# Another order of each engine's pieces in a fused attention and expert stage, with every chunk normalised ahead of it

## The chip, the cores and the metric

The kernel is one program on one core of a Trainium2 chip. It drives five engines, each with an instruction stream of its own: PE (TensorE, matrix products), DVE (VectorE), ACT (ScalarE), POOL (GpSimd) and SP (SyncE, which only starts transfers). They meet by semaphores alone. The metric is the time of one execution in microseconds (us). Matmuls here are in fp32 (two passes per product) or in a rounded fp32 form (one pass).

## What is computed

Two layers run over x of 32 sequences, 64 positions and 128 features, with a context of the same shape. Layer 0 is cross attention with 16 heads of 8, then eight experts of which each row takes two, and one shared expert; layer 1 is an mLSTM cross attention and 32 experts. The change lies in layer 0:

```python
def _L0_xattn_ref(Q, K, V, W_q, b_q, W_k, b_k, W_v, b_v, W_o, b_o):
    q, k, v = Q @ W_q.T + b_q, K @ W_k.T + b_k, V @ W_v.T + b_v   # split in 16 heads of 8
    scores = jnp.einsum('bhqd,bhkd->bhqk', q, k) / jnp.sqrt(jnp.float32(d_k))
    attn = jax.nn.softmax(scores, axis=-1)
    out = jnp.einsum('bhqk,bhkd->bhqd', attn, v)
    return out.transpose(0, 2, 1, 3).reshape(B, S, H * d_k) @ W_o.T + b_o

# L0 ffn, on the layer norm of x after the attention was added
scores = jax.nn.softmax(xf @ gate_w.T, axis=-1)
_, idx = lax.top_k(scores + gate_b, 2)             # rw: the two chosen scores, else 0
h = jax.nn.silu((xf @ w1 + b1) * (xf @ w3 + b3))   # per expert, 176 hidden columns
y = sum over experts of rw * (h @ w2 + b2), and the shared expert
```

## The kernel before

The 2048 rows are 16 tiles of 128 rows, in four chunks of four tiles (512 rows). The fused stage computes the attention of a chunk while it computes the experts of an earlier one. All its work is dealt out to slots, numbered s. `SLOTS` is 13: a chunk's attention takes thirteen slots, three for each tile (index j) and one more, and its experts have 13 tiles of 128 hidden columns, one to a slot. Tile n of the experts is computed in slot s = n + `FIRST`, with `FIRST` 19. So slots 0 to 18 hold attention alone, slots 19 to 51 both, and slots 52 to 70 experts alone; the last tile's remaining pieces follow.

The order is written out by hand, once for each engine (`fused_pool` L364, `fused_dve` L440, `fused_act` L621, `fused_pe` L748), and each engine takes its pieces strictly in that order. The pieces of the attention, for tile j and half h of the heads: `scores` (PE, L797), `softmax` (DVE, row maximum L453 and subtraction L457), `exps` (ACT, L637), `turn` (PE transposes, L810), `copy_turned` (ACT, L643), `weighted` (PE, L825), and once per tile `normalise` (DVE, L469 and L470). Per chunk there are `project` (PE, key and query products, L770 and L772), copies of keys and queries (ACT), `spread_keys` (DVE, L446), `values` (PE, twice, L784), `spread_values`, `turn_output` (L833), `outputs` (L839). The scores have one pair of PSUM banks, 6 and 7, so that a half's scores wait for the previous half's subtraction.

The experts' loop, per tile n: `spread_routing` (PE, L867, tile n-1), `up_and_gate` (PE, six passes, L873 to L875), `down` (PE, L901, tile n-2), `up` (ACT, L675), `gated` (DVE, L543), `activate` (ACT, L666 and L668), `weigh` (DVE, L534), `hidden` (POOL, L392). The gate product of a tile waits for `gated` of the tile before, the up product for its `up`.

Between the two lies `routed_at`: the chunk's output is added to x (`add`, L477), layer norm statistics are taken (`ln_variance`, L334 to L342), POOL takes the root (`ln_root`, L347), DVE scales (`ln_scale`, L356), PE transposes (`ln_turn`, L761), ACT copies, PE makes the logits (`score_experts`, L850), DVE routes (`route`, L492 to L512), PE turns the routing. The same layer norm pieces stand ahead of the attention: chunk 0's before the slots, those of chunks 1 to 3 in slots 0 to 8 (`ln_ahead_at`), with their `ln_scale` on DVE. Behind the experts `finished_at` does them for the next layer. The experts' weights are split in a high and a low part in slots 4 to 16 (`split_high` L651 on ACT, `split_low` L380 on POOL).

Each engine's list runs: its piece of attention, a call of `slot()` (which does `step`: the experts' pieces, then the layer norm and routing pieces), the next piece of attention, and so on. Thus the softmax of a half stands on DVE next to the scores that it needs, and turn, copy and weighted product of one half follow each other closely.

## Time and profile before

| | us |
|---|---|
| median of 3 runs | 569.06 (568.64 to 569.47) |
| the profiled execution | 569.59 |
| its span, first to last instruction | 567.7 |

| engine | busy us | share of the span |
|---|---|---|
| PE | 365.5 | 64% |
| DVE | 274.3 | 48% |
| POOL | 212.9 | 38% |
| ACT | 190.6 | 34% |

The profile is of one execution. Its page cuts the span in 40 slices with the busy share of each engine; further views group instructions by line, list them in order of time, say what ended an idle stretch, and sum the busy time in chosen stretches. The granted clock is the clock that TensorE was let run at, 1.00 for 2.4 GHz and 0.50 for 1.2 GHz. In the timeline a row is a run of equal instructions: start, length, engine, line, what is written and read, their count, and in brackets the idle time before with what ended it. A matmul's end is modelled, so successive rows of PE overlap a little; the distance of starts says more.

### The profile page before, as it was taken

What the parts mean: (1) busy time and instruction counts of PE and PEld (TensorE: products, weight loads), DVE (VectorE), ACT (ScalarE), POOL (GpSimd) and SP (SyncE); (2) the same over time, 40 slices, a digit from 0 to 9 for tenths busy, and PEclk for the clock granted to TensorE, in tenths of its full rate; (3) what the DMA queues carried; (4) which work ended last, traced back from release to release, by engine and by line L of the source; (5) the groups of instructions that cost most, each with busy time, mean ns of one, the idle gap of its engine ahead of it and who ended that gap; (6) DMA issues with size and microseconds to landing.
All of it is one profiled execution on the core that took longest, in us unless ns stands there. A gap on an engine that the chain in (4) does not pass through costs nothing.

```text
span 567.7 us, 7133 instructions
## 1 busy us (share of the span) xinstructions
PE 365.5 (64%) x2542; PEld 246.4 (43%) x2542; DVE 274.3 (48%) x772; ACT 190.6 (34%) x329; POOL 212.9 (38%) x216
## 2 busy tenths in 40 slices
PE   2667858998889987998889818666171243345400
PEld 1344645675556654665555204445160243345400
DVE  5564466567557666646665210455748501000203
ACT  1223433655466654566566232221010021001000
POOL 2033231324233232335345440222410277888770
PEclk9755665999989988999999765555555668666755
DMA  6940000000000000009000200000020123333346
GB/s 176 344 170 1 0 2 2 0 1 1 1 2 1 1 0 2 0 2 369 2 0 1 79 10 2 2 0 0 0 74 2 30 65 47 47 47 46 34 37 222
DMA packets 20695, 25.83 MB, mean 46 GB/s; under 512 B 6514, under 2 KB 16082, under 8 KB 20276
## 3 DMA queue, kind: packets, MB, share of 16 engines
q1 hardware_dynamic: 12792, 18.48, 9.7%
q0 software_dynamic: 6144, 4.72, 6.1%
q10 hardware_dynamic: 1728, 2.23, 1.2%
q8 instruction: 18, 0.29, 0.2%
q14 instruction: 13, 0.11, 0.1%
HBM read 18.52 MB, written 6.77 MB: 45 GB/s over the span
## 4 chain that ended last, share of the span: by engine, by line
PE 32%; DVE 26%; POOL 15%; issue 12%; ACT 10%; DMA 5%; SPq 0%; ACTq 0%; DVEq 0%; POOLq 0%
POOL sums L1355 8%; POOL slots L1345 5%; PE ps L901 4%; PE ps L1157 3%; DVE prob L457 3%; ACT up_a L675 3%; DVE smax L453 3%; PE ps L873 3%; PE ps L875 3%; PE ps L874 2%; ACT hact L666 2%; DVE zbuf L543 2%; DVE xn L356 2%; PE ps L1182 2%; PE ps L797 2%
## 5 line engine op out<-in xcount | busy, mean ns | idle before, releaser
L392 POOL TENSOR_TENSOR hT<-hact,hbuf 128x512 f32<-128x512 f32 x52 | 66.2, 1274 | 135.0 <-ACT hact L668 114.2
L543 DVE SCALAR_TENSOR_TENSOR zbuf<-ps,b_sb,up_a 128x512 f32<-128x512 f32 x52 | 39.0, 750 | 64.5 <-ACT up_a L675 61.7
L901 PE MATMUL ps<-hT,wexp_sb 128*128 128x512 f32 x104 | 56.1, 622 | 2.2 <-POOL hT L392 2.2
L873 PE MATMUL ps<-xh,wh 128*128 128x512 f32 x104 | 54.0, 519 | 1.1 <-ACT up_a L675 1.1
L637 ACT ACTIVATE prob<-prob 128x512 f32<-128x512 f32 x32 | 20.2, 631 | 98.7 <-DVE prob L457 98.7
L1345 POOL DMA_INDIRECT slots<-slot_rows,slot_row x32 | 30.9, 967 | 42.1 <-DMA slot_rows<-gsel 32.6
L875 PE MATMUL ps<-xh,wl 128*128 128x512 f32 x104 | 43.6, 419 | 0.0
L874 PE MATMUL ps<-xl,wh 128*128 128x512 f32 x104 | 43.5, 419 | 0.0
L534 DVE SCALAR_TENSOR_TENSOR hbuf<-zbuf,ps 128x512 f32<-128x512 f32 x52 | 35.5, 684 | 9.2 <-PE ps L867 6.7
L1457 DVE TENSOR_TENSOR zbuf<-hact,ps 96x512 f32<-96x512 f32 x8 | 5.5, 683 | 69.9 <-PE ps L1545 69.9
L666 ACT ACTIVATE hact<-zbuf 128x512 f32<-128x512 f32 x52 | 32.5, 624 | 17.1 <-DVE zbuf L543 17.0
L1536 PE MATMUL ps<-ident_sb,slots 128*128 128x128 f32 x32 | 8.0, 398 | 46.0 <-DMA slots<-slot_rows,slot_row 46.0
L675 ACT ACTIVATE up_a<-ps,b_sb 128x512 f32<-128x512 f32 x52 | 35.0, 672 | 2.6 <-PE ps L875 2.6
L668 ACT ACTIVATE hact<-hact 128x512 f32<-128x512 f32 x52 | 32.8, 631 | 1.7
L1490 ACT ACTIVATE up_a<-ps 128x512 f32<-128x512 f32 x8 | 4.8, 597 | 84.3 <-PE ps L1536 84.3
L453 DVE TENSOR_REDUCE smax<-ps 128x8 f32<-128x512 f32 x32 | 21.9, 685 | 19.2 <-PE ps L797 19.0
L347 POOL TENSOR_TENSOR ln_rstd<-ln_var,minus_half 128x4 f32<-128x4 f32 x12 | 12.4, 1033 | 49.4 <-DVE ln_var L342 49.3
L825 PE MATMUL ps<-vbd,probT 128*64 128x18 f32 x512 | 24.7, 233 | 9.1 <-ACT probT L643 8.6
L797 PE MATMUL ps<-kbd,qT 32*64 32x256 f32 x256 | 26.1, 484 | 4.9 <-DVE prob L457 3.3
L825 PEld LDWEIGHTS ps<-vbd,probT 128*64 128x64 f32 x512 | 21.4, 164 | 17.2 <-ACT probT L643 11.2
L1157 PE MATMUL ps<-by_query,by_key 6*128 (+1 forms) x32 | 19.4, 709 | 12.8 <-ACT by_key L1129 12.8
L1355 POOL DMA_INDIRECT sums<-y_early,slot_row x16 | 25.2, 1576 | 5.5 <-issue 4.6
(215 smaller groups left out, 754.8 us busy)
## 6 DMA issues: line engine op xcount, KB each, us to landing
wexp_sb<-in_wexp SPq DMA_DIRECT2D x1, 5120.0 KB, 16.2
wexp_sb<-in_wexp SPq DMA_DIRECT2D x1, 2496.0 KB, 10.5
sums<-zeros SPq DMA_DIRECT2D x2, 1088.0 KB, 8.0
wl_raw<-in_wexp SPq DMA_DIRECT2D x1, 1664.0 KB, 7.5
x_sb<-in_x SPq DMA_DIRECT2D x4, 256.0 KB, 5.7
ctxT_sb<-in_ctxT ACTq DMA_DIRECT2D x4, 256.0 KB, 6.9
ctx_tok<-in_ctx SPq DMA_DIRECT2D x1, 1024.0 KB
slot_rows<-rows_all SPq DMA_DIRECT2D x4, 256.0 KB, 2.3
```

What stands on the lines that cost most here:

```text
L392: pool.tensor_tensor(hT[:, n % 2, :], hact[:, n % 2, :], hbuf[:, n % 2, :], ALU.mult).then_inc(h_ready, 1)
L453: st.step(dve.tensor_reduce(mx, sc, AX.X, ALU.max))
L543: dve.scalar_tensor_tensor(zbuf[:, n % 2, :], ps[:, GATE, :], w["b3"][:, k:k + 1], up_a[:, n % 2, :], ALU.add, ALU.mult).then_inc(z_ready, 1)
L666: act.activation(hact[:, n % 2, :], zbuf[:, n % 2, :], ACT.Tanh, scale=0.5).then_inc(tanh_done, 1)
L675: act.activation(up_a[:, n % 2, :], ps[:, UP, :], ACT.Identity, bias=w["b1"][:, k:k + 1]).then_inc(up_ready, 1)
L825: last = pe.matmul(ps[S * b2:S * b2 + S, WEIGHED, hp * W:(hp + 1) * W], probT[:, h, q, S * b2:S * b2 + S], vbd[:, 2 * j + b2, hp, :, :], s ...
L873: pe.matmul(o, high, xh[:, cols], start=True, stop=False, skip_group_check=True)
L874: pe.matmul(o, high, xl[:, cols], start=False, stop=False, skip_group_check=True)
L875: return pe.matmul(o, low, xh[:, cols], start=False, stop=True, skip_group_check=True)
L901: pe.matmul(ps[:, DOWN, :], w["wexp0"][:, k, 2 * P:3 * P], hT[:, n % 2, :], start=False, stop=(k == HT - 1), skip_group_check=True).then_i ...
L1345: pool.indirect_dma_start(slots[:, e, :], None, slot_rows, bass.IndirectOffsetOnAxis(ap=slot_row[:, e:e + 1], axis=0)).then_inc(gathered[n ...
L1355: pool.indirect_dma_start(sums[e % ACCS], bass.IndirectOffsetOnAxis(ap=slot_row[:, e:e + 1], axis=0), y_of(n)[:, j, :], None, compute_op=A ...
```

## The change

The slot stays, and so does nearly all that is computed; the order inside and between slots is another, and some pieces change engine.

- Each engine's list becomes one loop over s with `finish` (layer norm, routing), `attend` (attention, a function of chunk and slot in it), the experts' pieces, and on DVE `attend_late` (`normalise`). `scores` and `softmax` of a half stand in one slot, `exps` in the next, `turn` and `copy_turned` and `weighted` in the ones behind. PE's slot begins with the attention, then come the experts' pieces, then `finish`.
- The second half's scores take the pair of banks 1 and 2 (`UP`, `GATE`) as long as the experts haven't begun (`score_banks`).
- The layer norm of all four chunks is worked out before slot 0: statistics on DVE, roots and the scaling of chunks 1 to 3 on POOL; `add_bo` for all chunks stands there too. PE's and ACT's parts for chunks 2 and 3 lie in slots 0 to 2. `ln_scale` of the two later layer norms moves from DVE to POOL as well.
- `spread_values` of the second half moves from DVE to ACT.
- The routing pieces start at index 3 of the following thirteen slots instead of 0, and stand further apart; `route` is cut in two, `route` and `choose`, in two slots.
- `FIRST` is 21 instead of 19, the weights' split begins in slot 6 instead of 4. So slots 0 to 20 hold attention alone, 21 to 51 both, 52 to 72 experts alone.

The diff, cut to its core (what the removed main loops of the engines did is in the listing above):

```diff
         DOWN, UP, GATE, SHARED = 0, 1, 2, 3
         EXPERT_TILES = CHUNKS * HT
         SLOTS = 3 * TPC + 1
-        FIRST = SLOTS + 6
+        FIRST = SLOTS + 8
         DOWN_LAG = 2
         STEPS = EXPERT_TILES + DOWN_LAG
         LAST_SLOT = FIRST + STEPS + 4
-        W_FROM = 4
+        W_FROM = 6
         wh = wh_all[:, :, 0:2 * P]
 
...
+        def score_banks(c, j, hf):
+
+            return UP if hf and SLOTS * c + 3 * j + hf + 2 < FIRST else K_BANK
+
+        def score_halves_before(m, bank):
+
+            return max([i + 1 for i in range(m) if score_banks(i // 8, i % 8 // 2, i % 2) == bank], default=0)
...
+        def xn_place(L, c):
+            return c % 2 if L is A else int(L is Bf)
+
+        def ln_scale(eng, L, c):
+            eng.wait_ge(L.ln_rstd_ready, c + 1)
+            eng.wait_ge(L.turned, max(c - (L is A), 0))
+            if L is A:
+                eng.wait_ge(L.xn_ready, c)
+            if L is not A:
+                eng.wait_ge(A.turned, CHUNKS)
             for j in range(TPC):
                 i = c * TPC + j
-                last = dve.tensor_scalar(xn[:, L is Bf, j, :], x[:, i, :], ln_mv[:, i, 0:1], ln_rstd[:, i:i + 1],
+                last = eng.tensor_scalar(xn[:, xn_place(L, c), j, :], x[:, i, :], ln_mv[:, i, 0:1], ln_rstd[:, i:i + 1],
...
-                    ln_root(pool, A, c)
-                if i == 1:
-                    add_bo(c)
+                if s % SLOTS == 2 and s // SLOTS + 1 < CHUNKS:
+                    double_context(s // SLOTS + 1)
                 c, i = routed_at(s)
-                if i == 0:
+                if i == 3:
                     ln_root(pool, Bf, c)
-                if i == 2:
+                    ln_scale(pool, Bf, c)
+                if i == 5:
                     split_x(c)
                 c, t = finished_at(n)
-                if t == 1:
+                if t == 2:
                     ln_root(pool, C, c)
...
             ln_root(pool, A, 0)
             loaded_for(pool, "proj")
             double_context(0)
+            for c in range(1, CHUNKS):
+                ln_root(pool, A, c)
+                ln_scale(pool, A, c)
             loaded_for(pool, "attn")
-            add_bo(0)
             for c in range(CHUNKS):
...
-                    slot()
-                    slot()
-                slot()
-            for s in range(SLOTS * CHUNKS, LAST_SLOT):
...
+            def finish(s, n):
+                c, i = routed_at(s)
+                if i == 3:
+                    add(c)
+                    ln_variance(dve, Bf, c)
+                if i == 6:
+                    centre_logits(c)
+                if i == 7:
+                    route(c)
+                if i == 8:
+                    choose(c)
+                if i == 9:
+                    copy_routing(c)
+                c, t = finished_at(n)
+                if t == 2:
+                    add_experts(c)
+                    ln_variance(dve, C, c)
+
+            def attend(c, q):
+                j, i = divmod(q, 3)
+                if c < CHUNKS and j < TPC and i < 2:
+                    softmax(c, j, i)
+                if q == SLOTS - 1 and c + 1 < CHUNKS:
+                    spread_keys(c + 1)
+
+            def attend_late(c, q):
+                if q % 3 == 1 and q > 1 and c < CHUNKS:
+                    normalise(c, q // 3 - 1)
+                if q == 0 and 0 < c <= CHUNKS:
+                    normalise(c - 1, TPC - 1)
+
             def step(s, n):
+                finish(s, n)
+                attend(*divmod(s, SLOTS))
                 if 1 <= n <= EXPERT_TILES:
                     dve.wait_ge(z_ready, n)
                     weigh(n - 1)
                 if 0 <= n < EXPERT_TILES:
                     gated(n)
-                c, i = ln_ahead_at(s)
-                if i == 0:
-                    dve.wait_ge(load_x[c], 16)
-                    ln_variance(dve, A, c)
-                if i == 1:
-                    ln_scale(dve, A, c)
...
-            ln_variance(dve, A, 0)
+
+            for c in range(2):
+                dve.wait_ge(load_x[c], 16)
+                ln_variance(dve, A, c)
             ln_scale(dve, A, 0)
+            for c in range(2, CHUNKS):
+                dve.wait_ge(load_x[c], 16)
+                ln_variance(dve, A, c)
             loaded_for(dve, "proj")
             spread_keys(0)
-            softmax(0, 0, 0)
-            spread_values(0)
...
-                c, i = ln_ahead_at(s)
-                if i == 2:
-                    ln_copy(act, A, c)
+                if s in (1, 2):
+                    ln_copy(act, A, s + 1)
...
+            def attend(c, q):
+                j, i = divmod(q, 3)
+                if c < CHUNKS and i == 0 and j > 0:
+                    copy_turned(c, j - 1, 1)
+                if c < CHUNKS and q == 0:
+                    spread_values(c, 0)
+                if c < CHUNKS and i == 1:
+                    exps(c, j, 0)
+                if q == 1:
+                    if c < CHUNKS:
+                        spread_values(c, 1)
+                    if 0 < c <= CHUNKS:
+                        copy_output(c - 1)
+                if c < CHUNKS and i == 2:
+                    exps(c, j, 1)
+                    copy_turned(c, j, 0)
+                if c + 1 < CHUNKS and q == SLOTS - 2:
+                    copy_keys(c + 1)
+                if c + 1 < CHUNKS and q == SLOTS - 1:
+                    copy_queries(c + 1)
+
+            def step(s, n):
+                if 1 <= n <= EXPERT_TILES:
+                    activate(n - 1)
+                finish(s, n)
+                attend(*divmod(s, SLOTS))
+                if 0 <= n < EXPERT_TILES:
+                    up(n)
+
             ln_copy(act, A, 0)
...
+                bank = score_banks(c, j, hf)
+                if j == 0:
                     pe.wait_ge(qT_ready, c + 1)
                     pe.wait_ge(kbd_ready, c + 1)
-                else:
-                    pe.wait_ge(centred, half_of(c, j, hf))
+                pe.wait_ge(centred, score_halves_before(half_of(c, j, hf), bank))
                 for i in (2 * hf, 2 * hf + 1):
                     for b2 in range(2):
                         b = 2 * j + b2
-                        last = pe.matmul(ps[S * b2:S * b2 + S, K_BANK + i % 2, 0:4 * S],
+                        last = pe.matmul(ps[S * b2:S * b2 + S, bank + i % 2, 0:4 * S],
                                          qT[32 * i:32 * i + 32, b * S:b * S + S],
                                          kbd[32 * i:32 * i + 32, :, b * S:b * S + S], start=True, stop=True)
...
+                    pe.wait_ge(centred, score_halves_before(half_of(CHUNKS, 0, 0), UP))
                 if k == 0:
...
+            def attend(c, q):
+                j, i = divmod(q, 3)
+                if c < CHUNKS and j < TPC and i < 2:
+                    scores(c, j, i)
+                if c < CHUNKS and j > 0 and i == 0:
+                    turn(c, j - 1, 1)
+                    weighted(c, j - 1, 0)
+                if c < CHUNKS and j > 0 and i == 1:
+                    weighted(c, j - 1, 1)
+                if q == 0 and 0 < c <= CHUNKS:
+                    weighted(c - 1, TPC - 1, 1)
+                if q < 2 and c < CHUNKS:
+                    values(c, q)
+                if q == 1 and 0 < c <= CHUNKS:
+                    turn_output(c - 1)
+                if q == 2 and 0 < c <= CHUNKS:
+                    outputs(c - 1)
+                if c < CHUNKS and i == 2:
+                    turn(c, j, 0)
+                if q == SLOTS - 2 and c + 1 < CHUNKS:
+                    project(c + 1)
+
+            def finish(s, n):
+                if s in (0, 1):
+                    ln_turn(A, s + 2)
+                c, i = routed_at(s)
+                if i == 4:
+                    ln_turn(Bf, c)
+                if i == 5:
+                    score_experts(c)
+                if i == 8:
+                    turn_routing(c)
+                c, t = finished_at(n)
+                if t == 1:
+                    turn_y(c)
+                if t == 3:
+                    ln_turn(C, c)
+                if n == STEPS + 1:
+                    for c in range(CHUNKS - 1):
+                        gate_products(c)
+
             def step(s, n):
+                attend(*divmod(s, SLOTS))
                 if 1 <= n <= EXPERT_TILES:
                     spread_routing(n - 1)
                 if 0 <= n < EXPERT_TILES:
                     up_and_gate(n)
                 if DOWN_LAG <= n < EXPERT_TILES + DOWN_LAG:
                     down(n - DOWN_LAG)
-                c, i = ln_ahead_at(s)
-                if i == 2:
-                    ln_turn(A, c)
-                c, i = routed_at(s)
...
+                finish(s, n)
+
             ln_turn(A, 0)
             loaded_for(pe, "proj")
             project(0)
-            scores(0, 0, 0)
```

## Rows read from the trace of the kernel before

**Rows 1.** The page's slices: PE busy and granted clock, in tenths, 14.2 us each.

```profile
PE   2667858998889987998889818666171243345400
...
PEclk9755665999989988999999765555555668666755
```

**Rows 2.** Windows: stretch, length, then each engine's busy us (instructions), PEclk, DMA share, GB/s.

```profile
16.00:94.00 78.00, 54.97 (x436) 35.69 (x436) 43.36 (x133) 25.07 (x52) 20.75 (x25) 0.60 0.26 89
94.00:253.00 159.00, 144.30 (x962) 95.25 (x959) 99.82 (x245) 90.26 (x158) 48.57 (x40) 0.93 0.00 1
253.00:311.40 58.40, 52.42 (x204) 32.88 (x203) 36.85 (x92) 36.66 (x61) 26.48 (x22) 1.00 0.22 90
```

**Rows 3.** L873's instructions, and PE timeline (start us, length us): spreads opening two slots.

```profile
L873 PE MATMUL ps<-xh,wh x104: 389/522/988, 94.2 to 309.7; 128*128 128x512 f32 x104
...
253.38 0.38 PE L867 MATMUL ps<-rw3T,sel_sb 96*128 96x512 bf16 x1
...
311.39 0.38 PE L867 MATMUL ps<-rw3T,sel_sb 96*128 96x512 bf16 x1
```

**Rows 4.** Timeline of all engines, one attention group of three slots before any expert tile.

```profile
33.13 1.13 PE L797 MATMUL ps<-kbd,qT 32*64 32x256 f32 x8
...
38.27 2.11 DVE L356 TENSOR_SCALAR xn<-x_sb,ln_mv,ln_rstd 128x128 f32<-128x128 f32 x4 [0.65 <-POOL ln_rstd L347]
...
43.88 1.13 PE L797 MATMUL ps<-kbd,qT 32*64 32x256 f32 x8
```

**Rows 5.** PE timeline at the lower clock: weighted, key product, values, logits.

```profile
28.41 1.05 PE L825 MATMUL ps<-vbd,probT 128*64 128x18 f32 x16
...
54.45 2.07 PE L770 MATMUL ps<-ctxT_sb,wkT_sb 128*128 128x512 f32 x2
...
64.46 2.07 PE L784 MATMUL ps<-wvT_sb,ctxdup 128*128 128x128 f32 x8
...
82.82 1.87 PE L850 MATMUL ps<-gwT_sb,xnT_all 128*128 128x8 f32 x8
```

**Rows 6.** PE timeline at the upper clock: spread, spread, scores, spread.

```profile
172.67 0.38 PE L867 MATMUL ps<-rw3T,sel_sb 96*128 96x512 bf16 x1
...
175.59 0.38 PE L867 MATMUL ps<-rw3T,sel_sb 96*128 96x512 bf16 x1
...
178.16 0.66 PE L797 MATMUL ps<-kbd,qT 32*64 32x256 f32 x8
...
179.91 0.39 PE L867 MATMUL ps<-rw3T,sel_sb 96*128 96x512 bf16 x1
```

**Rows 7.** ACT timeline, late expert slots: two successive copies of the up product.

```profile
308.22 0.67 ACT L675 ACTIVATE up_a<-ps,b_sb 128x512 f32<-128x512 f32 x1
...
310.91 0.67 ACT L675 ACTIVATE up_a<-ps,b_sb 128x512 f32<-128x512 f32 x1
```

**Rows 8.** DVE timeline: first operation of the routing, and the one after its last.

```profile
148.77 0.18 DVE L492 TENSOR_REDUCE lsum<-logit 128x4 f32<-128x32 f32 x1
...
152.42 0.68 DVE L453 TENSOR_REDUCE smax<-ps 128x8 f32<-128x512 f32 x1
```

**Rows 9.** A POOL scalar operation on a 128x128 tile, by tile; DVE's four of ln_scale, timeline.

```profile
L1306 POOL TENSOR_SCALAR diag_big<-ident_sb x1: 579/579/579, 322.8 to 322.8; 128x128 f32<-128x128 f32 x1
...
290.25 1.10 DVE L356 TENSOR_SCALAR xn<-x_sb,ln_mv,ln_rstd 128x128 f32<-128x128 f32 x4
```

**Rows 10.** PE timeline: the first scores.

```profile
16.25 0.66 PE L797 MATMUL ps<-kbd,qT 32*64 32x256 f32 x8 [1.43 <-DVE kbd L446]
```

**Rows 11.** Windows, columns as in rows 2: attention alone; experts alone.

```profile
24.00:54.00 30.00, 21.30 (x174) 13.16 (x168) 18.04 (x55) 9.58 (x20) 11.04 (x13) 0.50 0.39 124
...
289.00:311.00 22.00, 21.31 (x79) 13.01 (x78) 12.44 (x20) 15.29 (x26) 10.20 (x8) 1.00 0.00 1
```

**Rows 12.** Timeline behind the last expert tile: ln_scale on DVE, then PE's transposes of it.

```profile
322.32 1.12 DVE L356 TENSOR_SCALAR xn<-x_sb,ln_mv,ln_rstd 128x128 f32<-128x128 f32 x4 [1.12 <-POOL ln_rstd L347]
...
325.45 0.66 PE L761 MATMUL ps<-ident_sb,xn 128*128 128x128 f32 x4
```

More of the change, by code:

```diff
@@ L310, in routed_at @@
             c, i = divmod(s - SLOTS, SLOTS)
-            return (c, i) if 0 <= c < CHUNKS and i < 6 else (None, None)
+            return (c, i) if 0 <= c < CHUNKS else (None, None)
         def finished_at(n):
@@ L419, in fused_pool @@
             double_context(0)
+            for c in range(1, CHUNKS):
+                ln_root(pool, A, c)
+                ln_scale(pool, A, c)
             loaded_for(pool, "attn")
-            add_bo(0)
             for c in range(CHUNKS):
-                for j in range(TPC):
-                    slot()
-                    if j == 1 and c + 1 < CHUNKS:
-                        double_context(c + 1)
-                    slot()
-                    slot()
-                slot()
-            for s in range(SLOTS * CHUNKS, LAST_SLOT):
-                slot()
+                add_bo(c)
+            for s in range(LAST_SLOT):
+                step(s, s - FIRST)
         def vbd_block(bank, half):
@@ L458, in softmax @@
                                   ALU.subtract).then_inc(centred, 1)
-            def spread_values(c):
-                dve.wait_ge(v_proj, 2 * c + 2)
-                for half in range(2):
-                    last = dve.tensor_copy(*vbd_block(1, half))
-                last.then_inc(v_ready, 1)
             def normalise(c, j):
@@ L630, in spread_values @@
                 for half in range(2):
-                    last = act.activation(*vbd_block(0, half), ACT.Copy)
-                last.then_inc(v_ready_act, 1)
+                    last = act.activation(*vbd_block(h, half), ACT.Copy)
+                last.then_inc(v_ready, 1)
             def exps(c, j, hf):
@@ L744, in fused_act @@
-            for s in range(SLOTS * CHUNKS, LAST_SLOT):
-                slot()
+            copy_keys(0)
+            copy_queries(0)
+            ln_copy(act, A, 1)
+            for s in range(LAST_SLOT):
+                step(s, s - FIRST)
             copy_gates(CHUNKS - 1)
@@ L760, in ln_turn @@
                 for j in range(TPC):
-                    last = pe.transpose(ps[:, SHARED, j * P:(j + 1) * P], xn[:, L is Bf, j, :], ident[:, :])
+                    last = pe.transpose(ps[:, SHARED, j * P:(j + 1) * P], xn[:, xn_place(L, c), j, :], ident[:, :])
                 last.then_inc(L.turned, 1)
@@ L949, in fused_pe @@
             project(0)
-            scores(0, 0, 0)
-            values(0, 0)
-            values(0, 1)
-            scores(0, 0, 1)
-            for c in range(CHUNKS):
-                for j in range(TPC):
-                    if j + 1 < TPC:
-                        scores(c, j + 1, 0)
-                    elif c + 1 < CHUNKS:
-                        project(c + 1)
-                    if j == 0 and c > 0:
-                        outputs(c - 1)
-                    slot()
-                    turn(c, j, 0)
-                    slot()
-                    if j + 1 < TPC:
-                        scores(c, j + 1, 1)
-                    elif c + 1 < CHUNKS:
-                        scores(c + 1, 0, 0)
-                    turn(c, j, 1)
-                    weighted(c, j, 0)
-                    slot()
-                    weighted(c, j, 1)
-                if c + 1 < CHUNKS:
-                    scores(c + 1, 0, 1)
-                    values(c + 1, 0)
-                slot()
-                turn_output(c)
-                if c + 1 < CHUNKS:
-                    values(c + 1, 1)
-            outputs(CHUNKS - 1)
-            for s in range(SLOTS * CHUNKS, LAST_SLOT):
-                slot()
+            ln_turn(A, 1)
+            for s in range(LAST_SLOT):
+                step(s, s - FIRST)
             gate_products(CHUNKS - 1)
```

137 lines of the change are left out of this document (19 added, 118 removed).

## The prediction

> **What bounds the kernel now.** I began with the page's slices [rows 1]. PE's digits are 7 to 9 up to the 23rd slice, and the clock digits are 5 and 6 in slices 3 to 7, then mostly 9. So two regimes follow each other in the fused stage, and the third part of the span (mLSTM, 32 experts) isn't touched. Next I cut the stage by its slots. The first up product starts at 94.2 [rows 3], slot 19; the spread that opens slot 52 starts at 253.38 and the one of the last tile, slot 71, at 311.39 [rows 3]. That last start is my marker: what follows it is the same chain in both kernels. The first scores start at 16.25 [rows 10]. This gives
>
> - attention alone: 94.2 - 16.3 = 77.9 us, of it some 71 for slots 0 to 18 (3.7 a slot)
> - both: 253.4 - 94.2 = 159.2 us for 33 slots, 4.82 a slot
> - experts alone: 311.4 - 253.4 = 58.0 us for 19 slots, 3.05 a slot.
>
> The windows [rows 2] say what limits each. In the first, PE is busy 55.0 of 78, DVE 43.4, ACT 25.1, at a clock of 0.60: no engine is full, so the order is the limit. The group of three slots shows it: scores at 33.13 and the next tile's at 43.88 [rows 4], 10.75 us for three slots, while PE has two scores, two turns and two weighted products in it, 1.05 to 1.13 each at the lower clock [rows 4, 5], 6.5 in all. The rest is waiting for a softmax made in the same slot, and for `ln_scale` of the chunk ahead, 2.11 us at 38.27, which sits in DVE's list ahead of the next softmax [rows 4]. In the second window PE is busy 144.3 of 159 at 0.93: PE is nearly the bound there. In the third it is 52.4 of 58.4; late in it PE is busy 21.3 of 22 at 1.00 [rows 11].
>
> **The floor of a mixed slot.** Starts of PE rows that follow without idling give the demand at the upper clock. Spread to spread with one turn between is 2.92 (172.67 to 175.59); with scores, turn and weighted 4.32 (175.59 to 179.91), of it 1.75 from scores to spread [rows 6]. So one turn is about 0.45 to 0.6, the experts' own slot 2.46, the trio 1.75. A chunk of thirteen slots then needs 13 x 2.46 = 32.0, eight trios less some overlap 13.4, and values, outputs, key and query products, layer norm turns, logits, routing, b2 and y turns, which I estimate at half of their lower clock rows (2.07 for a projection or for values, 1.87 for logits [rows 5]) as 8.8: together 54.2, or 4.17 a slot. The 4.82 of before is thus 0.65 above it, a part of which is the clock of 0.93.
>
> **The change part by part.** (a) *Start.* DVE takes the statistics of chunk 1 before it scales chunk 0; POOL then roots and scales beside `spread_keys`. One set of scalings is 1.10 on DVE when it runs alone and 2.11 beside POOL [rows 4, 9]; nearest for POOL is 0.58 for one 128x128 scalar operation [rows 9], 2.3 for four. All this lies before the scores that wait for `spread_keys` at 16.25 [rows 10]; I take +0.7, with 0 and +3 as ends. First scores at 17.
>
> (b) *Attention alone, 21 slots.* Softmax, exps, turn and weighted now lie a slot apart, the halves have their own banks, and the layer norm ahead is gone. What is late next is PE itself at the lower clock. Slots 0 to 2 with both values, two layer norm turns and their hand-overs through ACT: 6 us. Slots 3 to 10: 16 blocks of 1.09 = 17.4. Slots 11 to 15: eight blocks of 1.1, three of 2.0 (values twice, outputs), both projections 4.0 = 18.8. Slots 16 to 20 and the turn of 21: thirteen blocks and the logits, 16.1. So the first up product would start at 17 + 58.3 = 75.3 with the lower clock throughout. At the upper clock a chain binds instead: scores 0.66, the two softmax operations 1.4, exps 0.6, copy 0.6, turn 0.6, weighted 0.6 and hand-overs, about 4.7 for three slots; with the products of the chunk's end this gives 55. PE had 1.00 where it was 97% busy and 0.50 where it was busy 71% [rows 11]; at the lower clock it would be over 90% busy here, at the upper some 75%. So it may rise and fall, and I take the middle, 66: 28.2 earlier than 94.2. The weights' split (13 slots) and their loading end before slot 21, so they cost nothing; were they late, PE would wait in slot 21.
>
> The Trainium skill (TensorE: Matmul & The Clock Gate, Part 4: PE-mode transpose) says that transposes don't count as PE activity for the clock. That speaks against this part, where a third of the blocks are transposes; by it the figure would be the lower clock's. It is a rival below.
>
> (c) *Both, 31 slots.* PE's demand stays, its waits should shrink: softmax of a slot is used by PE two slots on. The largest loop left is ACT's `up`, `gated`, the two of `activate`, 2.69 from one to the next [rows 7], plus some 0.8 of attention work on ACT in a slot: 3.5, under 4.17. DVE's `route` was 3.65 in one piece (148.77 to 152.42) [rows 8] and is now in two slots; it sits ahead of softmax, but DVE has slack (99.8 of 159 [rows 2]). `ln_scale` on POOL waits for DVE's statistics with `hidden` of the next tile queued behind it; POOL is busy 48.6 of 159 [rows 2] and `down` uses `hidden` two slots later, so it hides unless slots are short. Bounds: 4.17 (the floor) and 4.82 (as now). I take 4.4, near the floor, since nothing but PE has a loop over 4: 31 x 4.4 = 136.4, against 159.2 for 33.
>
> (d) *Experts alone, 21 slots.* Two slots more move here, 2 x 2.5 = 5, but the routing of the last chunk is spread, and it lies here as before with 2.5 us slots, where the POOL root and scaling (3.3 us) do show. Before: 58.0 less 19 x 2.46 is 11.3 for turns, logits, outputs and stalls. Now 51.7 + 9.3 = 61, ends 58 and 64.
>
> (e) *Behind the marker.* The last `ln_scale` goes to POOL, 2.3 in place of the 1.12 at 322.32; PE starts its transposes only at 325.45, after gate products, so 2.0 us of cover hides it [rows 12]. Without that cover it costs 1.2. The same pieces are one slot later in lists that hold nothing else. I take +0.5, with 0 and +2.
>
> **The sum.** Marker at 66 + 136.4 + 61 = 263.4 instead of 311.4: -48.0; +0.5 behind it: -47.5. The profiled execution was 569.59, so 522.1; the median of the runs is 0.5 lower, so 521.5.
>
> **Rivals.**
> 1. *Attention alone stays at the lower clock* (the transposes' rule above, or any other reason): 75.3 in place of 66, so 521.5 + 9.3 = 530.8. For it: slices 3 to 7 at 5 and 6 [rows 1]. Against: the transposes among them were present in mixed slots as well, and those had 0.93 [rows 2]. Chance 0.15.
> 2. *The mixed slots don't get shorter*: waits of one in-order list for another take the old ones' place. 75.3 + 31 x 4.82 + 62 = 286.7, -24.7 at the marker, 544.8. For it: at four engines with one list each, any late piece holds up all. Against: no loop found above 4.17. Chance 0.13.
> 3. *Slower than before: the clock falls in the mixed slots.* There a slot costs about 1.7 times 4.17 at the lower clock (scores 1.13 [rows 4] against 0.66 [rows 6]), 7.1. If every mixed slot ran so: 31 x (7.1 - 4.4) = 84 more, 605. It decides from a mean of 5.95 a slot (48 / 31 above 4.4), that is over half of the slots at the lower clock, for which PE would have to idle often. Against: 0.93 now with more idling [rows 2]. Chance 0.05.
> 4. *It doesn't do what it says*: the new orders serialise at some hand-over (a bank, a layer norm piece that needs the same slot) and the time is about the same, 565 to 573. Chance 0.05.
>
> **How the numbers follow.** The forecast has 0.62. Its own range is from a floor slot and a mostly upper clock (58 + 130 + 60 = 248, so -63 and 506) to slow ends (72 + 143 + 64 = 279, -32 and 537.5). To hold the time 8 times in 10 I reach over rival 1 and towards rival 2: 506 to 543. Faster by over 0.2% (about what a measurement of this kernel can tell from no change) 0.92, within it 0.03, slower 0.05: rivals 1 and 2 are faster too, rival 4 is shared between the three.
>
> **What would show it.** First up product near 66 (75 with a clock of 0.5: rival 1); PE busy over 93% from there to the end of the mixed slots, 136 us long (150: rival 2; a clock under 0.8: rival 3); scores one tile apart 5 to 7 us, no DVE wait for a root before slot 0's end; the marker near 263, and then the same 256 us. I am wrong if PE idles in mixed slots for a list of DVE or ACT, or if POOL's scaling costs well over 0.6 for one tile.

## The result

The changed kernel took 547.53 us (median of 4 runs, 544.94 to 549.03), the kernel before 569.26 beside it: a ratio of 0.961 [0.957, 0.966]. It is faster, as forecast, but by 21.7 us and not by 47.5, and 547.5 lies outside the range of 506 to 543. The profiled execution took 549.03 with a span of 547.2, against 569.59 and 567.7. One execution of the runs below, the profiled one of e11, was over 1.5% above the fastest of its kernel, and neither its time nor its stretches are used.

The page's slices of the changed kernel, beside [rows 1] (here 13.7 us each): most digits of PE in slices 2 to 6 are up, the clock under them is not, and the clock has a 5 in slice 18, after the mixed slots, where it had none.

```profile
PE   2899799989998998798797357772341262444400
...
PEclk9756669999999999959798855555555666666755
```

The windows of the changed kernel, cut where the prediction cut (columns as in [rows 2]): attention alone, both, experts alone, the rest.

```profile
16.70:75.60 58.90, 53.39 (x424) 36.52 (x425) 29.05 (x70) 25.86 (x56) 28.78 (x36) 0.58 0.34 116
75.60:212.50 136.90, 128.47 (x941) 85.12 (x939) 92.52 (x235) 90.58 (x156) 58.58 (x54) 0.99 0.00 1
212.50:290.10 77.60, 67.12 (x228) 42.19 (x229) 37.44 (x90) 41.39 (x67) 35.21 (x32) 0.87 0.17 68
290.10:547.00 256.90, 110.99 (x940) 82.39 (x938) 84.72 (x263) 35.51 (x56) 116.52 (x126) 0.59 0.21 41
```

The cuts come from PE's timeline of the changed kernel: first scores, first up product, the spread that opens slot 52, and that of the last tile, the marker ([rows 10], [rows 3]).

```profile
16.70 0.66 PE L780 MATMUL ps<-kbd,qT 32*64 32x256 f32 x8 [0.57 <-issue]
...
75.60 0.78 PE L856 MATMUL ps<-xh,wh 128*128 128x512 f32 x1
...
212.53 0.39 PE L850 MATMUL ps<-rw3T,sel_sb 96*128 96x512 bf16 x1
...
290.10 0.38 PE L850 MATMUL ps<-rw3T,sel_sb 96*128 96x512 bf16 x1
```

| | before | forecast | after | after - forecast |
|---|---|---|---|---|
| first scores | 16.3 | 17 | 16.7 | -0.3 |
| first scores to first up product | 77.9 | 49 | 58.9 | +9.9 |
| both, 31 slots (before 33) | 159.2 | 136.4 | 136.9 | +0.5 |
| experts alone, 21 slots (before 19) | 58.0 | 61 | 77.6 | +16.6 |
| behind the marker | 256.3 | 256.8 | 257.1 | +0.3 |

Two terms missed, and they are 26.5 of the 27.0 between the forecast span (520.2) and this one. For experts alone the waits of the changed kernel, 212.5 to 290 (who waited for whom: us, times, longest), name the place. POOL's `hidden` waits 26.0 us for `hbuf`; in the same stretch of before that sum was 11.3 in 4 waits.

```profile
POOL hT L391 <- DVE hbuf L525: 26.0, 8, 4.4
...
PE ps L744 <- POOL xn L355: 5.7, 2, 3.0
```

POOL's waiting costs nothing by itself; what stands behind it does: PE waits 5.7 us for the scaled rows (`xn`). The timeline of the changed kernel shows the chain once, for the last chunk's first layer norm; it comes again at 262 for the third chunk's second.

```profile
222.11 0.68 DVE L465 TENSOR_TENSOR x_sb<-x_sb,ps 128x512 f32<-128x512 f32 x1
...
224.15 0.17 DVE L336 TENSOR_SCALAR ln_var<-ln_mv 128x4 f32<-128x4 f32 x1
224.26 0.69 DVE L525 SCALAR_TENSOR_TENSOR hbuf<-zbuf,ps 128x512 f32<-128x512 f32 x1
...
225.08 1.29 POOL L391 TENSOR_TENSOR hT<-hact,hbuf 128x512 f32<-128x512 f32 x1 [2.93 <-DVE hbuf L525]
...
226.34 1.03 POOL L341 TENSOR_TENSOR ln_rstd<-ln_var,minus_half 128x4 f32<-128x4 f32 x1
...
227.47 3.12 POOL L355 TENSOR_SCALAR xn<-x_sb,ln_mv,ln_rstd 128x128 f32<-128x128 f32 x4
...
230.65 0.66 PE L744 MATMUL ps<-ident_sb,xn 128*128 128x128 f32 x4 [2.98 <-POOL xn L355]
231.34 0.60 ACT L361 ACTIVATE xnT_all<-ps 128x512 f32<-128x512 f32 x1 [1.71 <-PE ps L744]
...
231.99 0.61 PE L850 MATMUL ps<-rw3T,sel_sb 96*128 96x512 bf16 x1 [0.69 <-ACT xnT_all L361]
```

Read it from the top. DVE's add and statistics now stand ahead of `weigh` in its step, so `hbuf` starts only behind them (224.26). POOL's `hidden` waits for it, and the root stands behind `hidden`: the variance was there at 224.32, the root starts at 226.34. Then four scalings take 3.12, and PE's turn starts at 230.65, 8.54 us after the start of the add ("add to turn" below). Since PE's list is in order, the 2.98 are lost; the next spread then waits for ACT's copy (0.69).

The same chain in the timeline of the kernel before:

```profile
255.93 0.68 DVE L477 TENSOR_TENSOR x_sb<-x_sb,ps 128x512 f32<-128x512 f32 x1
...
258.21 1.01 POOL L347 TENSOR_TENSOR ln_rstd<-ln_var,minus_half 128x4 f32<-128x4 f32 x1 [2.25 <-DVE ln_var L342]
...
259.19 1.29 POOL L392 TENSOR_TENSOR hT<-hact,hbuf 128x512 f32<-128x512 f32 x1
...
259.35 1.99 DVE L356 TENSOR_SCALAR xn<-x_sb,ln_mv,ln_rstd 128x128 f32<-128x128 f32 x4
...
262.07 0.63 PE L761 MATMUL ps<-ident_sb,xn 128*128 128x128 f32 x4 [0.41 <-DVE hbuf L534]
```

There add and statistics closed DVE's step, the root ran ahead of `hidden`, and add to turn was 6.14. In the changed kernel a stretch at the lower clock level (0.50, 1.2 GHz; 1.00 is 2.4) follows the idle time (windows of the changed kernel):

```profile
217.00:231.30 14.30, 11.00 (x46) 6.96 (x44) 7.31 (x18) 7.67 (x13) 8.67 (x9) 1.00 0.58 226
231.30:244.90 13.60, 12.40 (x31) 8.44 (x31) 4.99 (x16) 5.35 (x9) 4.30 (x4) 0.50 0.35 149
...
265.40:272.20 6.80, 5.61 (x13) 3.50 (x14) 1.44 (x2) 1.74 (x3) 2.96 (x3) 0.50 0.00 0
```

It is 20.4 us in all, with PE busy 18.0 of them; about half of that, 9 us, is what the clock took (an estimate: passes of the up product that follow each other start 0.43 us apart there, and 0.23 at the upper level). The spreads are 7.0, 6.9 and 4.7 us apart around the first and 7.1 and 4.6 around the second, where an undisturbed slot is 2.5.

### The profile page after: what moved, and what is told of

Read it like the earlier page. It is cut to its first block, busy times and chain, and to the rows that moved or that the text cites. A ratio compares the mean times of both kernels' runs of the same rounds, so it can differ in the third digit from the quotient of the medians.

```text
span 547.2 us, 7140 instructions
## 1 busy us (share of the span) xinstructions
PE 365.3 (67%) x2542; PEld 249.0 (46%) x2542; DVE 257.0 (47%) x720; ACT 197.1 (36%) x337; POOL 247.9 (45%) x260
## 4 chain that ended last, share of the span: by engine, by line
POOL 15%; PE 13%; DVE 10%; issue 5%; DMA 4%; ACT 3%; SPq 0%; ACTq 0%; DVEq 0%; POOLq 0%
POOL sums L1333 8%; POOL slots L1323 5%; PE ps L1135 3%; PE ps L1160 2%; DMA sums<-y_late,slot_row 1%; PE ps L986 1%; DMA sums_in<-sums 1%; DVE zbuf L534 1%; PE ps L1138 1%; PE ps L900 1%; ACT hact L648 1%; PE ps L901 1%; ACT up_a L657 1%; DMA fg_r<-gates 1%; PE ps L226 1%
## 5 line engine op out<-in xcount | busy, mean ns | idle before, releaser
L355 POOL TENSOR_SCALAR xn<-x_sb,ln_mv,ln_rstd 128x128 f32<-128x128 f32 x44 | 35.3, 814 | 1.2
L1333 POOL DMA_INDIRECT sums<-y_late,slot_row x16 | 24.9, 1558 | 7.0 <-issue 4.3
L744 PE MATMUL ps<-ident_sb,xn 128*128 128x128 f32 x48 | 10.4, 356 | 26.3 <-POOL xn L355 15.5
L1514 PEld LDWEIGHTS ps<-ident_sb,slots 128*128 128x128 f32 x32 | 5.4, 208 | 47.4 <-DMA slots<-slot_rows,slot_row 47.4
## 6 DMA issues: line engine op xcount, KB each, us to landing
wexp_sb<-in_wexp SPq DMA_DIRECT2D x1, 5120.0 KB, 16.3
```

The lines of the kernel that those rows point to most:

```text
L1333: pool.indirect_dma_start(sums[e % ACCS], bass.IndirectOffsetOnAxis(ap=slot_row[:, e:e + 1], axis=0), y_of(n)[:, j, :], None, compute_op=A ...
```

## The experiments

All kernels start from the changed one. The table holds the ratio to the kernel before on the same chip (where more than one run was made), and the stretches of the profiled execution, cut as above.

| | median us | ratio [95%] | first up at | both, per slot | experts alone | marker |
|---|---|---|---|---|---|---|
| before | 569.06 | 1 | 94.2 | 4.82 (33) | 58.0 (19) | 311.4 |
| changed | 547.53 | 0.961 [0.957, 0.966] | 75.6 | 4.42 (31) | 77.6 (21) | 290.1 |
| e1 scaling on DVE | 542.82 | 0.953 [0.949, 0.956] | 71.3 | 4.57 | 71.8 | 284.9 |
| e2 the same, late only | 541.32 (one run) | | 71.3 | 4.49 | 74.4 | 284.9 |
| e9 POOL's pieces first | 539.35 | 0.945 [0.942, 0.948] | 74.3 | 4.36 | 75.5 | 284.9 |
| e7 both | 530.99 | 0.932 [0.927, 0.937] | 71.4 | 4.34 | 68.4 | 274.4 |
| e8 e7, turn a slot later | 532.66 | 0.933 [0.929, 0.936] | 74.3 | 4.33 (30) | 70.8 (22) | 275.1 |
| e10 e7, ACT's copy first | 524.34 | 0.922 [0.915, 0.929] | 70.2 | 4.23 | 64.9 | 266.3 |
| e11 e7, all scaling on DVE | 529.23 | 0.929 [0.924, 0.934] | | | | |
| e12 e10 with e11 | 524.89 | 0.923 [0.918, 0.927] | 72.1 | 4.24 | 64.9 | 268.4 |
| e3 extra fp32 products | 543.13 | 0.955 [0.949, 0.961] | 74.1 | 4.41 | 73.9 | 284.8 |
| e5 extra transposes | 544.16 (one run) | | 73.7 | 4.42 | 73.9 | 284.5 |
| e6 extra bf16 products | 548.40 | 0.959 [0.955, 0.963] | 78.5 | 4.52 | 73.9 | 292.5 |
| e4 turns as products | 549.12 (one run) | | 73.6 | 4.50 | 77.6 | 290.7 |

A stretch is that of one execution, and it varies where the code is the same. Up to the first up product only e2 has the changed kernel's code as it is: 71.3 against 75.6. In the mixed slots e2 to e6 have it: 4.41 to 4.52 a slot, 136.8 to 140.1 us. In the experts' slots e3 to e6 have it: 73.9 three times, and 77.6 in e4 as in the changed kernel; the two values differ in how long the clock stays low behind the idle time. An edit shows in a stretch only beyond these.

### Is it POOL's scaling?

e1 gives the scaling of both later layer norms back to DVE, ahead of `weigh` in the slot after the statistics, and leaves every other order of the change.

```diff
 # POOL, at i == 3 and t == 2
 ln_root(pool, Bf, c)
-ln_scale(pool, Bf, c)
 # DVE, in finish
+if i == 4:
+    ln_scale(dve, Bf, c)
+if t == 3:
+    ln_scale(dve, C, c)
```

> The scaling of the two later layer norms goes back from POOL to DVE, one slot behind the statistics; all else is the changed kernel. Theory A (POOL's four scalings of 3.1 us hold up PE's layer norm turns in the short slots, 3.0 and 2.7 us of idling, and the clock falls to the lower level behind each for 13.7 and 6.8 us): slots 52 to 72 take 64 us in place of 77.6, the clock is at least 0.95 there, the time is about 534 us. Theory B (the routing pieces of the last chunk are too far apart or too late for slots of 2.5 us whoever scales): slots 52 to 72 still take over 73 us, time over 543.

e2 does that only for the last chunk's first layer norm and for the last two chunks' second.

> As the run before, but only for the pieces that fall in slots with experts alone (the last chunk's first of the two layer norms, the last two chunks' second); in the mixed slots POOL still scales. If the mixed slots hide POOL's scaling, this gives the same as all on DVE within 1.5 us, with 31 mixed slots at 4.42 each. If the mixed slots pay for it too, all on DVE is faster than this by more than 2 us.

e1 is 0.9 points faster (0.953 against 0.961), some 5 us. Its timeline:

```profile
226.86 1.01 POOL L341 TENSOR_TENSOR ln_rstd<-ln_var,minus_half 128x4 f32<-128x4 f32 x1
...
227.90 1.11 DVE L355 TENSOR_SCALAR xn<-x_sb,ln_mv,ln_rstd 128x128 f32<-128x128 f32 x4 [1.76 <-POOL ln_rstd L341]
...
229.76 0.63 PE L746 MATMUL ps<-ident_sb,xn 128*128 128x128 f32 x4 [1.57 <-DVE hbuf L523]
...
232.14 0.61 PE L852 MATMUL ps<-rw3T,sel_sb 96*128 96x512 bf16 x1 [1.75 <-ACT xnT_all L361]
```

The scaling takes 1.11 in place of 3.12, yet PE still idles 1.57, and DVE now idles 1.76 for a root that still stands behind `hidden`. Add (222.65) to turn is 7.11, not 6.14. So the slow scaling is a part, and the root's place may be another. In the experts' slots 71.8 is 2.1 under the least of the same code. e1's mixed slots are dearer than the changed kernel's (4.57, at a clock of 0.96 in place of 0.99); why isn't shown. e2 gives no more than e1, and its 74.4 lies within what the same code gives.

The first up product comes earlier in e1 only in part by the edit. Chunk 0's later layer norm lies in slots 16 and 17, ahead of that product, and PE waits for it in the changed kernel (timeline):

```profile
65.94 1.11 PE L744 MATMUL ps<-ident_sb,xn 128*128 128x128 f32 x4 [2.82 <-POOL xn L355]
```

In e1 that wait is 1.89. e2 leaves this place alone and has 71.3 as well, so most of the 4.3 us is variation.

### Is it the place of the root?

e9 leaves root and scaling on POOL, but puts them ahead of `hidden`. e7 is e1 with the root ahead of `hidden`.

```diff
 def step(s, n):      # POOL
+    if i == 3: ln_root(pool, Bf, c)     # e9: and ln_scale
+    if t == 2: ln_root(pool, C, c)      # e9: and ln_scale
     if 1 <= n <= EXPERT_TILES:
         hidden(n - 1)
```

> The changed kernel, scaling still on POOL, but root and scaling ahead of that slot's product for the experts in POOL's list. Order alone: if the root's place behind that product (which waits for DVE's weigh, which waits for the statistics) was the larger part of the loss, slots 52 to 72 take 70 to 73 us in place of 77.6 and the time is 539 to 542. If the engine of the scaling was the larger part (four of 0.79 us against four of 0.28), slots 52 to 72 take over 75 us and the time is over 544, since the product for the experts is now held up by 4 us.

> Scaling on DVE as in the first run, and POOL takes the root of a chunk before that slot's product for the experts instead of behind it. Where the root waited for that product (root at 226.9 though the statistics were there at 224.85), DVE's scaling, with the experts' pieces queued behind it, comes 1 to 2 us earlier. Expected: slots 52 to 72 in 67 us against 71.8, time 538 to 540. If the wait isn't the root's but that of the shared bank for ACT's copy, under 1.5 us changes.

The timeline of e7:

```profile
215.59 0.68 DVE L464 TENSOR_TENSOR x_sb<-x_sb,ps 128x512 f32<-128x512 f32 x1
...
217.88 1.01 POOL L341 TENSOR_TENSOR ln_rstd<-ln_var,minus_half 128x4 f32<-128x4 f32 x1 [2.25 <-DVE ln_var L336]
...
218.85 1.29 POOL L391 TENSOR_TENSOR hT<-hact,hbuf 128x512 f32<-128x512 f32 x1
219.01 1.99 DVE L355 TENSOR_SCALAR xn<-x_sb,ln_mv,ln_rstd 128x128 f32<-128x128 f32 x4
...
221.74 0.63 PE L747 MATMUL ps<-ident_sb,xn 128*128 128x128 f32 x4 [0.41 <-DVE hbuf L524]
...
223.48 0.58 ACT L361 ACTIVATE xnT_all<-ps 128x512 f32<-128x512 f32 x1
...
224.12 0.39 PE L853 MATMUL ps<-rw3T,sel_sb 96*128 96x512 bf16 x1 [1.75 <-ACT xnT_all L361]
```

The root starts 0.08 us after the variance, `hidden` follows at once, and add to turn is 6.15, what it was before. The ratio is 0.932: 2.9 points, 16.6 us, under the changed kernel. The experts' slots take 68.4 us and the mixed ones 134.6, both under anything that the same code as in the changed kernel gave. And the timeline of e9:

```profile
221.30 1.03 POOL L341 TENSOR_TENSOR ln_rstd<-ln_var,minus_half 128x4 f32<-128x4 f32 x1 [2.24 <-DVE ln_var L336]
...
222.43 3.12 POOL L355 TENSOR_SCALAR xn<-x_sb,ln_mv,ln_rstd 128x128 f32<-128x128 f32 x4
...
225.52 2.48 POOL L391 TENSOR_TENSOR hT<-hact,hbuf 128x512 f32<-128x512 f32 x2
226.83 2.07 PE L886 MATMUL ps<-hT,wexp_sb 128*128 128x512 f32 x2 [3.15 <-POOL hT L391]
```

Here the scaling holds up `hidden`, and PE idles 3.15 in front of a down product instead. Still the ratio improves, to 0.945. Order alone is worth 1.7 points, engine alone 0.9, both 2.9, about the sum within the intervals. Each alone leaves PE an idle stretch of 1.6 or 3.2 us in the experts' slots; with both it is 0.4 at the turn. Where e9 gains isn't shown: its profiled execution was the slowest of its four (543.98), and its 75.5 us of experts' slots lie within what the same code gives.

### What is late next?

In e7 it is ACT: the copy of the turned tile stands behind the next tile's two activations, and the spread waits 1.75 for it. e10 puts `ln_copy` ahead of `activate`. e8 instead moves everything from the turn on, of both layer norms, and the first expert tile one slot later.

```diff
 def step(s, n):      # e10, ACT
+    if i == 5: ln_copy(act, Bf, c)
+    if t == 4: ln_copy(act, C, c)
     if 1 <= n <= EXPERT_TILES:
         activate(n - 1)
```

> Root first and scaling on DVE (the kernel at 531), and ACT copies the turned layer norm out of the shared bank before the two activations of that slot instead of behind them. PE's next spread waits 1.75 us for that copy at 224.1. Expected: 1.3 us less in each of the three layer norm places in slots 52 to 72, 64.5 us there, time 527 to 529. If the activations then arrive late and hold up the loop of up, gated and activate by as much, no change.

> As the run before, and PE turns the two later layer norms one slot further behind the scaling, with all that follows one slot later and the first expert tile in slot 22. If the distance in slots is what the short slots lack, the 6.6 and 5.5 us slots shrink to under 4 each and the clock doesn't fall: slots 52 on take 62 to 65 us for 22 slots, and the extra slot costs 3, so the time is 536 to 539. If the distance isn't it, the time is 2 to 4 us above the run before.

The timeline of e10, then its windows (both, experts alone):

```profile
217.14 0.63 PE L750 MATMUL ps<-ident_sb,xn 128*128 128x128 f32 x4 [0.42 <-DVE hbuf L524]
...
217.81 0.60 ACT L361 ACTIVATE xnT_all<-ps 128x512 f32<-128x512 f32 x1 [1.42 <-PE ps L750]
...
218.46 0.39 PE L856 MATMUL ps<-rw3T,sel_sb 96*128 96x512 bf16 x1 [0.69 <-ACT xnT_all L361]
```

```profile
70.20:201.40 131.20, 128.06 (x941) 85.38 (x939) 97.28 (x251) 88.64 (x155) 45.86 (x38) 0.99 0.01 1
201.40:266.30 64.90, 59.09 (x228) 36.83 (x229) 40.80 (x98) 41.69 (x69) 29.04 (x24) 1.00 0.20 82
```

The wait is down to 0.69, the clock is 1.00 in all of the experts' slots, and a mixed slot costs 4.23, near the floor of 4.17. The ratio is 0.922 [0.915, 0.929], 524.34 us: with e12 the fastest kernel of the study, 23 us under the changed one. (The interval touches e7's, [0.927, 0.937]; the experts' slots, 64.9 in e10 and in e12 against 68.4, show the gain more clearly.) Of the 23.8 us at the marker 12.7 lie in the experts' slots, 5.7 in the mixed ones, and 5.4 ahead of the first up product, where the same code varies by 4.3. e8 gains nothing over e7 (0.933): its experts' slots had the clock of 1.00 as well, but there are 22 of them. Distance isn't what lacked; the order inside a slot is.

e11 takes the up-front scaling of chunks 1 to 3 off POOL too, and e12 adds e10's edit.

```diff
-ln_scale(pool, A, c)      # POOL, c = 1..3
+ln_scale(dve, A, c)       # DVE, between and after the variances
```

> Root first and scaling on DVE, and the scaling of chunks 1 to 3 ahead of the slots on DVE too, two of them behind the spreading of the keys. POOL's 10 us of scaling there go; in the changed kernel PE waited 4.0 us for it in slots 0 to 2 and in slot 17. Expected: scores of slot 3 at 22 to 23 us in place of 24.9, first up product 2 us earlier, time 529. If DVE's softmax of slot 0 then comes later by as much, no change.

> Both of the last two edits together. Expected: their sum, 524 to 528; first up product at 69, slots 52 to 72 in 64.5 us.

Neither differs from its partner without it (0.929 and 0.932; 0.923 and 0.922). Whether POOL or DVE does the up-front scaling makes no difference that shows.

### What holds the clock down in attention alone?

e3 adds one fp32 product of 512 columns to each of slots 3 to 20, into a bank that nobody uses then; e5 adds eight transposes of 128 columns instead; e6 two bf16 products of 512 columns, which fill 96 of the 128 rows, in slots 6 to 20. e4 adds nothing, but makes the `turn` of slots under 21 an ordinary product with the identity.

```diff
 attend(*divmod(s, SLOTS))          # PE
+if 3 <= s < FIRST:                 # e3
+    pe.matmul(ps[:, DOWN, :], ident[:, :], ctxT[:, 0:N], start=True, stop=True)
```

> Adds one product of 512 columns in fp32 that nothing reads to PE's list in each of the slots 3 to 20 of the changed kernel. Theory C (the clock stays at the lower level in the attention alone because the small products and transposes there keep little of the array streaming, though PE counts as busy for 90% of the time): the clock rises to 0.9 or more in 30 to 75 us and the first up product starts at 62 to 68 us, the whole is 7 to 12 us faster than the changed kernel. Theory D (the clock doesn't hang on what the products are): 18 products of 0.85 us at the lower clock come on top, first up product at 88 to 91 us, 13 to 15 us slower.

> In place of the extra fp32 product, eight extra transposes of 128 columns, about as long on PE, which nothing reads, in slots 3 to 20. If transposes don't count as activity (the rule of the Trainium skill, TensorE: Matmul & The Clock Gate, Part 4), the clock stays at 0.5 to 0.65 between 30 and 70 us and the first up product comes at 90 us or later. If they count as the product did (which gave 1.00 from 34 us on), the clock is at 1.00 from 35 to 45 us on and the first up product is at 70 to 77 us.

> Two extra products of 512 columns in bf16 that nothing reads in each of the slots 6 to 20, about 0.4 us a slot at the upper clock where the fp32 one took 0.9. If the clock rises as with the fp32 product, the useful work needs about 57 us after 17 and the fillers 7: first up product at 66 to 70, time 538 to 542. If it takes as long a product as before to raise the clock, 18 to 20 us more at the lower clock than at the upper: first up product at 80 to 84.

> In the slots before the experts, the transposes of the probabilities are written as ordinary fp32 products with the identity. If transposes are what keeps the clock low (they don't count as activity), the clock rises to 0.9 there and the first up product starts before 72 us. If not, the 13 turns cost about 1 us more each at the lower clock: first up product at 82 to 90 us.

The window from 35 to 70 us, in this order: the changed kernel, e2 (the same code there), e3, e5, e6.

```profile
35.00:70.00 35.00, 30.68 (x244) 21.48 (x248) 17.36 (x43) 16.48 (x35) 15.14 (x20) 0.60 0.02 5
```

```profile
35.00:70.00 35.00, 29.09 (x282) 20.31 (x278) 20.00 (x56) 17.14 (x36) 14.38 (x19) 0.74 0.01 4
```

```profile
35.00:70.00 35.00, 34.37 (x310) 19.46 (x308) 19.67 (x47) 18.56 (x40) 15.92 (x21) 1.00 0.01 5
```

```profile
35.00:70.00 35.00, 34.33 (x397) 26.95 (x397) 19.91 (x48) 18.53 (x41) 15.92 (x21) 1.00 0.03 12
```

```profile
35.00:70.00 35.00, 32.33 (x263) 19.36 (x261) 17.41 (x42) 16.21 (x34) 14.34 (x20) 0.74 0.02 5
```

With more fp32 work of either kind on PE the clock rose to its upper level by 35 us and stayed there over the window. Transposes did it as products did. e6 shows no such effect: its 0.74 is e2's value, which has no added work at all (the kernels without added work lie between 0.60 and 0.74).

e4 must be looked at earlier. The window from 27 to 47 us, the changed kernel and e4:

```profile
27.00:47.00 20.00, 20.00 (x164) 12.52 (x163) 9.83 (x19) 9.58 (x20) 7.07 (x11) 0.50 0.46 140
```

```profile
27.00:47.00 20.00, 18.27 (x247) 13.48 (x240) 12.55 (x24) 11.11 (x24) 8.47 (x12) 1.00 0.45 136
```

With the turns as products PE had the upper level throughout, where no kernel with transposes and no added work has more than 0.57. Behind it the clock fell, and it was 0.50 from 48 to 78 us, into the mixed slots; so the time is the same.

The Trainium skill (TensorE: Matmul & The Clock Gate, Part 4: PE-mode transpose) says that a transpose doesn't count as PE activity in the way a product does. By that rule e5 would look like the changed kernel, 0.60, and this trace doesn't agree. e4 between 27 and 47 us is as the rule would have it. The two experiments speak against each other, and what holds the clock down in attention alone stays open.

The extra work eats what the clock gives. The first up product is at 74.1 and 73.7. In e3 18 pieces lie in that, two of them of 1.9 to 2.0 us and the others of about 1.0, some 20 us; without them the same clock would put it near 54 (an estimate; no kernel here had the clock without the extra work). The whole gains 0.6 points in e3 (0.955 against 0.961), the intervals overlap, and in the profile 3.7 of its 5.3 us show in the experts' slots, where the edit does nothing. e6 brought the first up product to 78.5, later than without its products.

## Why the prediction was right or wrong

**Direction and part (e): right. Part (c): the number right, one of its reasons not.** 31 mixed slots took 136.9 where 31 x 4.4 = 136.4 was forecast, with PE busy 128.5 of them at 0.99. No loop of another engine binds there, and e10's 4.23 agrees with the floor of 4.17. But "it hides unless slots are short", said of `ln_scale` on POOL, did not hold: of the 8.4 us that PE idled there, 5.8 were waits for it (waits of the changed kernel, 75.6 to 212.5).

```profile
PE ps L744 <- POOL xn L355: 5.8, 4, 1.6
```

With root and copy ahead and the scaling on DVE the mixed slots took 134.6 (e7) and 131.2 (e10). So 4.4 had room for a wait that it had not counted, and the close fit is partly luck. The rest was 257.1 after 256.3: +0.8 against +0.5.

**(a) Start: the sum right, a price wrong.** The first scores were at 16.7 against 17. But a tile's scaling on POOL costs 785 ns at least and 792 in the middle, not 580 (instructions of the line, answering to [rows 9]); the prediction's own sign of being wrong, "well over 0.6 for one tile", came true.

```profile
L355 POOL TENSOR_SCALAR xn<-x_sb,ln_mv,ln_rstd x44: 785/792/1551, 11.1 to 302.1; 128x128 f32<-128x128 f32 x44
```

The row of before had a constant and one operation; this one has two columns as scalars and two operations. I took "some 2.3 for four" where four took 3.12 to 3.88. Up front that costs PE 1.0 us once, at 19.48, and in slot 17 the 2.82 shown above; slots 0 to 2 took 8.9 us, not 6.

**(b) Attention alone: the choice of the clock was wrong.** The step "it may rise and fall, and I take the middle, 66" failed. The sum for the lower clock throughout, 75.3, came out at 75.6. That was rival 1's value, with 0.15. The premise "at the lower clock it would be over 90% busy here" was right (53.4 of 58.9), but the conclusion drawn from the two windows of [rows 11] was not: PE was busy for most of the stretch and the clock stayed at 0.58 all the same, from 27 to 47 us at 0.50 with PE busy all of the time. That a busy PE would bring the clock up was my inference, not a row. The chain at the upper clock, 55, is near what e3 suggests, 54. The sum of 75.3 has no term for the 2.82 in slot 17 and too little for slots 0 to 2, so its fit with 75.6 is partly luck too. How much of this stretch runs at the upper level also differs from one execution to another: e2, with the same code, had its first up product at 71.3. So +9.6 is the miss of this execution, and differences of under 5 us there are no evidence of an edit; with e2's the miss would still be 5.3. Why the clock stays low here is open.

**(d) Experts alone: the main failure, 16.6 of 26.7.** The step was "the routing of the last chunk is spread, and it lies here as before with 2.5 us slots, where the POOL root and scaling (3.3 us) do show". It priced the moved instructions, and not what they are queued with. Even that price is missing from the sum: before had 11.3 us over its bare slots, and the sum has 9.3 over the new ones, two less and without a reason, though it says that 3.3 more show. Measured are 25.9 over the same 51.7. Root and scaling are 4.15 us, and on the way to them stand now DVE's statistics ahead of `weigh` and POOL's `hidden` ahead of the root, so that add to turn grew from 6.14 to 8.54. PE idled 3.0 and 0.7 the first time and 2.7 and 0.7 the second, and then ran 20.4 us at the lower clock (9 us): my sum had 1.00 there, from [rows 2]. e7 and e10, which move only root, scaling (back to DVE) and copy, bring the stretch to 68.4 and 64.9; the same code as in the changed kernel gave 73.9 at the least. DVE's add and statistics stand ahead of `weigh` in every experiment, so what their place costs by itself isn't shown. The 61 forecast for the stretch wasn't reached by any kernel.

**The rivals.** Rival 2 gave 544.8, near the time measured, but for another reason: the mixed slots did get shorter. Its words, that waits of one in-order list for another take the old ones' place, fit the experts' slots, where I hadn't put them. The low clock of rival 1 came; whether for its first reason, the transposes, e4 and e5 leave open. With rival 1's value for (b) the sum is 530.8, and what is left to 547.5 is (d). The loops of four engines were checked in the one stretch where PE hides most of their lateness; the same check in the stretch with the shortest slots would have found the chain.

## What to carry to other kernels

When pieces of a chain are moved in lists that run in order, write the chain out once in the stretch with the shortest slots, with all that stands ahead of each piece in its own list, and compare it with the slots between its ends: here root and copy ahead of one experts' piece on POOL and on ACT, with the scaling on DVE, made the kernel 23 us faster (e10), 12.7 of them in the experts' slots. Short pieces that another engine waits for go ahead of the long loop's piece, and a slow one (3.1 us of scaling on POOL) goes where nothing is queued behind it. The place to look is not only that stretch: the same chain cost PE 5.8 us in the mixed slots and 2.8 in slot 17. An idle stretch of PE is priced with the clock behind it, and a forecast for a stretch that is at the lower clock now takes the lower clock as its likeliest value until a run shows otherwise.

## What the runs showed of the hardware

- A high busy share of PE did not mean the upper clock: attention alone had PE busy 53.4 of 58.9 at 0.58, and 20.0 of 20.0 at 0.50 between 27 and 47 us; the mixed slots had it busy 128.5 of 136.9 at 0.99. Extra fp32 products and extra fp32 transposes both brought 1.00 in the window of 35 to 70 us; extra bf16 products gave 0.74, no more than e2 had without them. Transposes written as products gave 1.00 between 27 and 47 us, with PE busy 18.3 of 20.0.
- After idling of 3.0 and 0.7 us, PE ran 13.6 us at the lower level although it was busy 12.4 of them; after e10's 0.42 and 0.69 it stayed at the upper. How long it lasts varies where the code is the same: the experts' slots had a clock of 0.87 and took 77.6 us in the changed kernel, and 0.93 and 73.9 in e3.
- A 128x128 fp32 `tensor_scalar` with two column operands takes 785 (least) and 792 ns (median) on POOL; four of them take 1.11 us on DVE alone (e1) and 1.99 while POOL works beside it (e7, and [rows 4] before).
